# Another order of the attention stages, and another share of the copies out of PSUM

## The edit

TensorE's order in a step changes from project 0, chunk 0, scores 0, chunk 1, project 1, scores 1, weighted, chunks 2 and 3, scores 2 and 3, chunk 4, output; to project 0 and 1, scores 0 and 1, weighted, chunks 0 to 2, scores 2 and 3, chunk 3, output, chunk 4. The copies of chunks 0 and 3 and of the latents' result (`u_sb`) go from ScalarE to VectorE, which had only chunk 4; ScalarE keeps chunks 1 and 2. The waits and the ring's numbering follow.

```diff
-        CHUNK_USE = (1, 2, 4, 5, 6)
+        CHUNK_USE = (2, 3, 4, 5, 6)
...
@@ VectorE
-            def pt_copy_last(m, ahead):
-                m.wait(dve, pt_done, CHUNKS, ahead, 5)
-                V.tensor_copy(pt[m.parity(ahead)][:, 1, 0:S], ring_ps[ring_bank(m, CHUNK_USE[4])]).then_inc(pt_last, 1)
+            def pt_copy(m, ahead, c):
+                dst, ps = pt[m.parity(ahead)], ring_ps[ring_bank(m, CHUNK_USE[c])]
+                m.wait(dve, pt_done, CHUNKS, ahead, c + 1)
+                if c == 0:
+                    V.tensor_copy(dst[:, :, KT_AT[2]:], ps.rearrange("p (u n) -> p u n", u=2)).then_inc(pt_out_v, 1)
+                else:
+                    V.tensor_copy(dst[:, c - 3, 0:S], ps).then_inc(pt_out_v, 1)
...
                     row_max(m, 2, 0)
+                    row_max(m, 2, 1)
                 if m.exists(3):
                     rotate(m, 3, 1)
+                if m.exists(1):
+                    pt_copy(m, 1, 0)
                 if m.exists(2):
-                    row_max(m, 2, 1)
                     row_recip(m, 2, 0)
+                if m.exists(0):
+                    m.wait(dve, pv_done, 1, 0, 1)
+                    V.tensor_copy(u_sb[:], u_ps).then_inc(u_out, 1)
...
                     row_recip(m, 2, 1)
...
                     row_max(m, 2, 2)
                     row_max(m, 2, 3)
                 if m.exists(1):
-                    pt_copy_last(m, 1)
+                    pt_copy(m, 1, 3)
+                    pt_copy(m, 1, 4)
@@ ScalarE
                     exponent(m, 1, 2)
                     exponent(m, 1, 3)
-                    pt_copy(m, 1, 0)
-                    pt_copy(m, 1, 1)
                 if m.exists(2):
                     exponent(m, 2, 0)
                     exponent(m, 2, 1)
-                if m.exists(0):
-                    m.wait(act, pv_done, 1, 0, 1)
-                    A.copy(u_sb[:], u_ps).then_inc(u_out, 1)
                 if m.exists(1):
+                    pt_copy(m, 1, 1)
                     pt_copy(m, 1, 2)
-                    pt_copy(m, 1, 3)
@@ TensorE: project
-                    m.wait(pe, pt_out, 4, 0, 4)
+                    m.wait(pe, pt_out_v, 3, 0, 2)
...
-                    m.wait(pe, pt_out, 4, 1, 1)
+                    m.wait(pe, pt_out_v, 3, 0, 3)
@@ TensorE: transposed
                 if c == 0:
-                    m.wait(pe, pt_last, 1, ahead - 1, 1)
...
+                    if m.exists(3):
+                        m.wait(pe, rope_mul, 2, 3, 1)
...
                 elif c == 1:
...
+                    if m.exists(3):
+                        m.wait(pe, rope_mul, 2, 3, 2)
...
                 elif c == 2:
-                    m.wait(pe, pt_out, 4, ahead, 2)
+                    m.wait(pe, pt_out_v, 3, ahead, 1)
                 else:
-                    m.wait(pe, pt_out, 4, ahead, 3)
+                    m.wait(pe, pt_out_a, 2, ahead, c - 2)
@@ TensorE: step
                 if m.exists(3):
                     project(m, 3, 0)
-                if m.exists(1):
-                    transposed(m, 1, 0)
+                    project(m, 3, 1)
                 if m.exists(2):
                     masks(m, 2, 0)
+                    masks(m, 2, 1)
                     scores(m, 2, 0)
-                if m.exists(1):
-                    transposed(m, 1, 1)
-                if m.exists(3):
-                    project(m, 3, 1)
-                if m.exists(2):
-                    masks(m, 2, 1)
                     scores(m, 2, 1)
                 if m.exists(0):
                     for kt in (1, 3, 2, 0):
                         weighted(m, 0, kt)
                 if m.exists(1):
+                    transposed(m, 1, 0)
+                    transposed(m, 1, 1)
                     transposed(m, 1, 2)
-                    transposed(m, 1, 3)
                 if m.exists(2):
                     masks(m, 2, 2)
                     masks(m, 2, 3)
                     scores(m, 2, 2)
                     scores(m, 2, 3)
                 if m.exists(1):
-                    transposed(m, 1, 4)
+                    transposed(m, 1, 3)
                 if m.exists(0):
                     output(m)
+                if m.exists(1):
+                    transposed(m, 1, 4)
```

More of the change, by code:

```diff
@@ L194, in two_layers @@
             "score_done", "max_done", "exp_done", "recip_done", "norm_done"))
-        pt_done, xt_lo_done, pt_out, pt_last = (sem(n) for n in ("pt_done", "xt_lo_done", "pt_out", "pt_last"))
+        pt_done, xt_lo_done, pt_out_a, pt_out_v = (sem(n) for n in ("pt_done", "xt_lo_done", "pt_out_a", "pt_out_v"))
         pv_done, u_out, pair_done, y_out = (sem(n) for n in ("pv_done", "u_out", "pair_done", "y_out"))
@@ L373, in attention_over @@
             engine.wait_ge(norm_done, 4 * LAST)
-            engine.wait_ge(pt_out, 4 * LAST)
-            engine.wait_ge(pt_last, LAST)
+            engine.wait_ge(pt_out_a, 2 * LAST)
+            engine.wait_ge(pt_out_v, 3 * LAST)
             engine.wait_ge(rope_add, 2 * LAST)
@@ L557, in rotate @@
             def rotate(m, ahead, i):
-                ps = ring_ps[ring_bank(m, 3 * i)]
+                ps = ring_ps[ring_bank(m, i)]
                 m.wait(dve, proj_done, 2, ahead, i + 1)
@@ L782, in pt_copy @@
                 m.wait(act, pt_done, CHUNKS, ahead, c + 1)
[L783 to L788, removed]
+                A.copy(dst[:, c - 1, KT_AT[1]:KT_AT[1] + S], ps).then_inc(pt_out_a, 1)
             def step(m):
@@ L900, in project @@
                 spot = m.spot(ahead)
-                out = ring_ps[ring_bank(m, 3 * i)]
+                out = ring_ps[ring_bank(m, i)]
                 cols = slice(P * i, P * (i + 1))
@@ L951, in transposed @@
                 if c == 0:
-                    m.wait(pe, pt_last, 1, ahead - 1, 1)
-                elif c == 1 and m.exists(3):
-                    m.wait(pe, rope_mul, 2, 3, 1)
+                    if m.exists(3):
+                        m.wait(pe, rope_mul, 2, 3, 1)
+                    else:
+                        m.wait(pe, pt_out_v, 3, ahead - 1, 2)
                 elif c == 1:
[L956 to L960, removed]
+                    if m.exists(3):
+                        m.wait(pe, rope_mul, 2, 3, 2)
+                    else:
+                        m.wait(pe, pt_out_v, 3, ahead - 1, 3)
                 elif c == 2:
-                    m.wait(pe, pt_out, 4, ahead, 2)
+                    m.wait(pe, pt_out_v, 3, ahead, 1)
                 else:
-                    m.wait(pe, pt_out, 4, ahead, 3)
+                    m.wait(pe, pt_out_a, 2, ahead, c - 2)
                 if c == 0:
@@ L977, in weighted @@
                     m.wait(pe, u_out, 1, ahead, U_BASE)
-                m.wait(pe, pt_out, 4, ahead, (4, 3, 1, 3)[kt])
+                if kt == 1:
+                    m.wait(pe, pt_out_a, 2, ahead, 2)
+                if kt == 2:
+                    m.wait(pe, pt_out_v, 3, ahead, 1)
                 if kt == 0:
-                    m.wait(pe, pt_last, 1, ahead, 1)
+                    m.wait(pe, pt_out_v, 3, ahead, 3)
                 n = S - kt * P
```

## What the kernel has to compute

```
k_lat = x @ w_kv_down.T                       # latents, 64 per token
q, k = rope(x @ wq.T), rope(k_lat @ w_k_up.T) # 16 heads of 64
probs = softmax(causal(q @ k.T / 8))
out = (probs @ v) @ wo.T                      # v = k_lat @ w_v_up.T
```

## Baseline

| | |
|---|---|
| median of 3 runs | 645.31 us |
| the profiled execution | 646.72 us |
| its span | 644.9 us |
| TensorE busy (matmul) | 587.1 us, 91% |
| VectorE busy | 363.0 us, 56% |
| ScalarE busy | 329.4 us, 51% |
| GpSimd busy | 290.1 us, 45% |
| mean granted TensorE clock | 0.976 of full speed |

### Profiler output for the unedited kernel

The page is one execution under the profiler, slowest core; times in us unless marked ns, Lnnn a source line. Parts: engine busy times, 40 slices in busy tenths (PEclk is TensorE's granted clock), DMA queues, the critical chain, the costliest instruction groups (busy, mean ns, idle before and its releaser), DMA issues.

```text
span 644.9 us, 10634 instructions
## 1 busy us (share of the span) xinstructions
PE 587.1 (91%) x3612; PEld 388.8 (60%) x3612; DVE 363.0 (56%) x1003; ACT 329.4 (51%) x843; POOL 290.1 (45%) x416
## 2 busy tenths in 40 slices
PE   2857999999999999999999989999998679999985
PEld 1534565666666665656666654866865346867854
DVE  4536756668676777666766623123131655667665
ACT  2505676676766676666757655245244335133140
POOL 2225666657987578966598625122121320101001
PEclk9998999999999999999999998999999778999998
DMA  8311233221111111011111000000000000000011
GB/s 203 70 50 49 100 120 100 82 91 43 56 50 50 50 50 66 35 67 42 58 42 58 33 1 18 1 17 16 0 16 33 17 33 0 2 16 16 4 30 33
DMA packets 20917, 29.31 MB, mean 45 GB/s; under 512 B 3396, under 2 KB 10180, under 8 KB 20616
## 3 DMA queue, kind: packets, MB, share of 16 engines
q1 hardware_dynamic: 20872, 28.75, 13.6%
HBM read 8.03 MB, written 1.05 MB: 14 GB/s over the span
## 4 chain that ended last, share of the span: by engine, by line
PE 61%; POOL 13%; DVE 9%; issue 7%; DMA 5%; ACT 2%; DVEq 1%; SPq 1%; POOLq 0%; ACTq 0%
PE banks L1084 10%; PE banks L937 10%; PE banks L944 9%; PE banks L983 8%; PE banks L1107 7%; POOL probs L415 4%; DMA rope_s<-rope_b 4%; PE banks L994 3%; POOL k_rot L407 2%; PE banks L1165 2%; POOL rstd L388 2%; PE banks L926 2%; PE banks L1147 1%; POOL xm L426 1%; DVE rope_b L561 1%
## 5 line engine op out<-in xcount | busy, mean ns | idle before, releaser
L775 ACT ACTIVATE probs<-banks,negmax 128x512 f32<-128x512 f32 (+3 forms) x256 | 132.0, 524 | 66.2 <-DVE negmax L567 63.6
L415 POOL TENSOR_SCALAR probs<-probs,recip 128x512 f32<-128x512 f32 (+3 forms) x256 | 132.7, 533 | 54.5 <-DVE recip L573 54.3
L567 DVE TENSOR_REDUCE negmax<-banks 128x2 f32<-128x1024 f32 (+3 forms) x128 | 102.2, 819 | 61.1 <-PE banks L937 60.9
L944 PEld LDWEIGHTS banks<-ident,probs 128*128 128x128 f32 x640 | 69.2, 141 | 66.9 <-issue 40.9
L944 PE MATMUL banks<-ident,probs 128*128 128x128 f32 x640 | 97.6, 283 | 4.6 <-POOL probs L415 3.2
L937 PE MATMUL banks<-k_rot,q_rot 64*128 64x256 f32 (+3 forms) x512 | 96.9, 476 | 3.3 <-POOL k_rot L407 3.3
L388 POOL TENSOR_TENSOR rstd<-vareps,minus_half 128x4 f32<-128x4 f32 x28 | 28.4, 1014 | 143.5 <-DVE vareps L515 143.5
L983 PE MATMUL banks<-pt,lat_tok 128*64 128x256 f32 (+3 forms) x512 | 76.0, 439 | 0.0
L407 POOL TENSOR_TENSOR q_rot<-rope_a,rope_s 128x512 f32<-128x512 f32 x32 | 40.8, 1276 | 49.0 <-DMA rope_s<-rope_b 49.0
L786 ACT COPY pt<-banks 128x512 f32<-128x512 f32 x64 | 37.9, 592 | 38.7 <-PE banks L944 38.7
L561 DVE TENSOR_TENSOR rope_b<-banks,rope 128x512 f32<-128x512 f32 x64 | 43.9, 686 | 17.2 <-PE banks L915 14.2
(11 more groups left out here) (147 smaller groups left out, 915.0 us busy)
## 6 DMA issues: line engine op xcount, KB each, us to landing
rope_s<-rope_b SPq DMA_DIRECT2D x128, 128.0 KB, 2.0
xn<-xns SPq DMA_DIRECT2D x11, 256.0 KB, 2.3
w<-in_w SPq DMA_DIRECT2D x2, 768.0 KB
rope<-in_rope SPq DMA_DIRECT2D x4, 256.0 KB, 10.5
we<-in_we SPq DMA_DIRECT2D x2, 512.0 KB
out_x<-x_sb SPq DMA_DIRECT2D x4, 256.0 KB, 2.3
x_sb<-in_x SPq DMA_DIRECT2D x1, 768.0 KB, 7.3
wqk_raw<-in_wqk SPq DMA_DIRECT2D x2, 384.0 KB, 12.9
```

What stands on the lines that cost most here:

```text
L415: last = nc.gpsimd.tensor_scalar(cols, cols, recip[:, par, k, u:u + 1], 1.0, ALU.mult, ALU.mult)
L567: V.tensor_reduce(negmax[:, par, k], score_ps[k % 2][:, :, 0:n], AX.X, ALU.max, negate=True).then_inc(max_done, 1)
L775: last = A.activation(probs[par][:, u, query_tile_at(j):query_tile_at(j + 1)], score_ps[k % 2][:, u, 0:P * (j + 1)], ACT.Exp, bias=negmax[ ...
L944: last = tr(ps[:, at + (j - kt) * P:at + (j - kt + 1) * P], probs[m.parity(ahead)][:, u, query_tile_at(j) + kt * P:query_tile_at(j) + (kt ...
```

## Expected

TensorE was taken to set the attention loop's step of about 10.1 us; stalls and waits less gains came to about 0.45 us a step, 14 us in all, 659 us. Predicted 660 us, range 640 to 672.

## Measured

New time over old: 1.0186, so slower.

The kernel after took 657.87 us (median, 656.72 to 659.66) against 646.42 us for the kernel before, run beside it on the same chip: a ratio of 1.0186, 95% interval 1.0129 to 1.0244. It is slower by 11.4 us.

What follows compares the result with a forecast made beforehand.

Steps and rivals of the forecast that it cites:

- the sum: Attention loop, per step: 0.55 + 0.1 + 0.15 - 0.13 - 0.2 = about 0.45 us, 14 us in all.
- The main cause: Third transposed chunk on the two-bank ring: starts 1.37 us after the first instead of 0.82, a stall of 0.55 us.
- The key projection's wait for the last chunk's copy: Key projection start: 1.37 us, less 0.41 for the chunk and at most 0.85 for the query projection; 0.1 us or more.
- The wait for the key rotation: Second chunk awaits the key rotation, now behind both first row maxima: an estimated 0.1 to 0.2 us.
- The gains: TensorE's new order: removes GpSimd's wait, 0.13 us a step, and saves switches between kinds of matmul, perhaps 0.2 us.
- switches: TensorE's new order saves some switches between kinds of matmul, perhaps 0.2 us a step.
- The saved wait for GpSimd: Transposes held by GpSimd's normalisation: 2.6 us in some 19 steps, 0.13 us each, removed by the new order.
- The step on the layernorm steps: Layernorm steps of the loop: with VectorE full, they may add a little to the loss; no size given.
- VectorE's 2 us of added copies a step: VectorE in the attention loop: gets three copies of 0.68 us, some 2 us a step.
- The other side: TensorE's queue: old order's switching and hidden waits cost 0.9 us a step, giving about 637 us; faster by over 1%: 0.20.

## Review

### Why the prediction was right, and where it was off

The forecast was 660 us and a loss of 0.45 us a step over 31 steps; 657.87 us was measured, and the loop lost 13.3 us, 0.43 us a step on average. That these agree so closely is partly luck: a plain step lost 0.56 us, terms of the sum that were too high and too low nearly cancelled, and 2.2 us came back in steps that were not plain.

- **The main cause was named and sized rightly.** TensorE transposes three chunks in a row into a ring of two PSUM banks, so the third waits until the first has been copied out. The third was forecast to start 1.37 us after the first instead of 0.82, a stall of 0.55; it starts 1.44 after it, where two chunks that nothing holds take 0.93, which makes 0.51. That the reuse of the banks is the cause was shown by runs: with the third chunk moved behind the second scores alone the kernel took 648.98 us and a plain step 10.35 us instead of 10.78; with the chunks spaced so that no three stand in a row and the last one ahead of the output matmuls it took 645.16 us, 0.9987 of before, and a plain step 10.20 us against 10.22 before.
- **The key projection's wait for the last chunk's copy was put too low.** 0.1 us or more was forecast, since the query projection was bounded at 0.85 us; it takes 0.78, and the wait was 0.25 us. With the last chunk moved ahead of the output matmuls alone the kernel took 650.92 us and a plain step fell by 0.35 us.
- **The wait for the key rotation was added to a stall that hides it.** It was forecast at 0.1 to 0.2 us on top of the stall. The second chunk's weight loads do stand idle for 0.15 us and begin just after the rotation ends. But the third chunk waits for the first one's copy in any case, so this wait lies inside the 1.44 us and adds nothing to the step. No run took it away, so this is read from the timeline, not shown.
- **0.1 us of the loss was no term of the sum.** The output matmuls take 0.89 us to the start of what comes next, which is now the last chunk, and 0.81 before; the projections lost 0.02 us beyond their wait. No run takes this apart.
- **The gains were 0.33 us in the sum, 0.30 us in a plain step, but not from where they were said to come.** The stretch of masks and scores in one piece gave 0.30 us; 0.2 had been guessed for switches. The saved wait for GpSimd was forecast at 0.13 us in every step, from 2.6 us of idle time in some 19 steps, of which GpSimd had ended 2.2. It is real (17.0 us of idle weight loads became 0.8), but in the kernel before it cost time in the uneven steps only: plain ones took 10.22 us whether a weight load had stood idle 0.76 us for GpSimd or not at all.
- **The step on the layernorm steps failed.** They were to "add a little" to the loss because VectorE is full there. VectorE is late there: the row statistics delay the row maxima, and the first of the two copies behind them holds the next query projection.

```profile
268.69 0.86 DVE L510 BATCH_NORM_STATS2 stats<-x_sb 128x6 f32<-128x128 f32 x4
...
270.90 0.99 DVE L567 TENSOR_REDUCE negmax<-banks 128x2 f32<-128x512 f32 x2
...
271.82 1.27 DVE L581 COPY pt<-banks 128x512 f32<-128x512 f32 x2
...
272.55 0.50 PE L912 MATMUL banks<-xt_hi,w_hi 128*128 128x512 f32 x1 [0.72 <-DVE pt L581]
```

  Such a step took 11.42 us, 0.64 more than a plain one. But the kernel before lost more in its own uneven steps, where GpSimd was late: 5.7 us over the loop against 3.5. The change won 2.2 us there.
- **VectorE's 2 us of added copies a step** were in the forecast as work, not as a term of their own, and a run bears that out for plain steps: with the copy of the latents' result back on ScalarE the kernel took 659.25 us, and a plain step 10.78 us as without that edit. VectorE's load counts in layernorm steps: there two of five fell from 11.4 to 10.79 us.

The other side, in which switching would cost the old order 0.9 us a step, was far off: the one stretch of masks and scores gave back 0.30 us.

### What to carry to other kernels

In a ring of PSUM banks, write down for each bank the time from the first write of one use to the start of the next (here 1.3 to 1.4 us: 0.7 us until the copy starts, 0.6 to 0.7 us of copying, some 0.05 us to be seen), and fill that time with TensorE work: the use itself, the other bank's use, and other stages between them. Moving the copy to another engine shortens it little (1.44 us with VectorE's copy, 1.33 with ScalarE's), and moving one stage can set up the same wait two stages on, so go through the whole ring after each move. When an order is changed to get rid of one wait, price what now stands in a row before counting the gain.

### What the runs showed of the hardware

The first of a row of 512-column projection matmuls takes longer to give way to the next than those behind it, and a wait in the middle of a row makes a second first one. In the kernel after the change, the two matmuls of the key projection started 0.34 us apart behind their wait (261.82 and 262.16). The first two of the query projection, which follow the last chunk without a wait, started 0.31 us apart (260.79 and 261.10), so most of this does not need a wait.

```profile
260.79 0.47 PE L912 MATMUL banks<-xt_hi,w_hi 128*128 128x512 f32 x1
261.10 0.39 PE L913 MATMUL banks<-xt_lo,w_hi 128*128 128x512 f32 x1
...
261.82 0.50 PE L918 MATMUL banks<-lat,w_hi 128*128 128x512 f32 x1
...
262.16 0.40 PE L919 MATMUL banks<-lat,w_lo 128*128 128x512 f32 x1
```

In the kernel with the last chunk moved ahead of the output matmuls, the key projection came directly behind the query projection and its matmuls started 0.23 us apart. That fits the 0.1 us by which that edit gained more than the wait itself; why the first one is slower stays open.

```profile
255.39 0.40 PE L914 MATMUL banks<-xt_hi,w_lo 128*128 128x512 f32 x1
255.62 0.39 PE L918 MATMUL banks<-lat,w_hi 128*128 128x512 f32 x1
255.85 0.40 PE L919 MATMUL banks<-lat,w_lo 128*128 128x512 f32 x1
```
